# Gate and up of an FFN stage by seven block products instead of eight, with the weights' sums streamed from DRAM

## What was changed

Two blocks of 512 tokens are taken as a pair. For each 128 gate columns and the same 128 up columns, [gate; up] x [block 0, block 1], with the contraction of 512 cut in two halves of 256, is a 2 x 2 by 2 x 2 product of blocks, made by the Strassen-Winograd form: 7 products of 4 matmuls each (2 weight tiles, 2 parts of x) in place of 8. Sums of weight blocks (S1 to S4) are built by GpSimd in the attention blocks, written to a DRAM tensor w_var [12, 128, 1792], and read back in a ring of three slots, one slice each, for every pair. Sums of x blocks (T1 to T4) are formed by VectorE out of PSUM after the transposes and split in high and low parts by ScalarE and GpSimd. Products that share a sum accumulate in one bank, which ScalarE copies out between them. Down makes two halves of 6 slices each: the first after the seventh slice, the second at the end of the pair. The bound above which a fallback path runs (EXACT) goes from 2^12 to 2^10; the weights here stay under it.

```diff
+    A21, A22, A11, A12, S1, S2, S3, S4 = range(8)
+    B11, B21, B22, T1, T2, T3, T4, B12 = range(8)
+        set_a, set_b, set_c = (0, 5), (1, 3), (2, 4)
...
+            def keep(n, j, more):                       # SyncE, attention stage
+                sp.wait_ge(var_built, 2 * n - 1 + j)
+                sp.dma_start(var_f[n - 1, j], stage[:, A22:, ...]).then_inc(var_out, 16)
+            def load_w(i):
+                sp.dma_start(ring[:, i % 3]..., w_var[i % MH]).then_inc(w_in[i % 3], 16)
+            def pair(p):
+                for m in range(MH):
+                    i = MH * p + m
+                    sp.wait_ge(p3_full, i + 1)
...
+                    if i + 3 < MH * NP:
+                        load_w(i + 3)
...
+                    if p > 0 and m == 0:
+                        load_rows(p)                    # acc <- x_mid, 2 x 1 MB
+                    if p + 1 < NP and m == 3:
+                        sp.wait_ge(xb_full, nth(TURNED, p, B21))
+                        for j in range(2):
+                            load_x2(p + 1, j)           # x2 <- x_mid, 2 x 1 MB
...
+            def block(n, ahead, first=False):           # GpSimd, attention stage
                 probabilities(n, 0)
                 x_scale(n + 1)
                 x_low_t(n + 1, (0, 1))
                 probabilities(n, 1)
                 x_low_t(n + 1, (2, 3))
                 probabilities(n, 2)
+                build(n, 0, first)                      # 2 copies of 128x512 int32, 4 sums of 128x256
                 probabilities(n, 3)
+                if ahead:
+                    rstd1(n + 2)
+                build(n, 1)
...
+                for m in range(MH):                     # ScalarE, pair
+                    i = MH * p + m
+                    snap1(i)                            # a1 <- bank, after P1
+                    if m:
+                        tanh2(i - 1)
+                        tanh1(i - 1)
+                    snap2(i)                            # a2 <- bank, after P1 + P6
+                    if m:
+                        h_high(i - 1, 0)
+                    snap3(i)                            # a3 <- bank, after P1 + P6 + P7
+                    if m:
+                        h_high(i - 1, 1)
...
+                for m in range(MH):                     # VectorE, pair
+                    i = MH * p + m
+                    if m:
+                        gate2(i - 1)                    # c22 = P5 + a3
+                    if m == HH + 1:
+                        first_half(p, more)             # results, next pair's stats2 and normalise2
+                    upper1(i)                           # c11 = P2 + a1
+                    if m:
+                        silu2(i - 1)
+                        silu1(i - 1)
+                        hidden1(i - 1)
+                        upper2(i - 1)                   # c12 = P5 + P3 + a2
+                        hidden2(i - 1)
+                    if p == 0 and m < HH or p == NP - 1 and m >= HH:
+                        largest_gu(i)                   # reduce_max over 128 x 1024
...
+            def strassen(i, bank, w, v, full, start):   # TensorE
+                if i % MH == 0:
+                    xv_low_ready(pe, i // MH, v)
+                terms = [(ring[:, i % 3, w - A22, k, :], xv[:, v, a, k, :]) for k in range(KH) for a in range(2)]
+                for j, (stat, mov) in enumerate(terms):
+                    last = nc.tensor.matmul(psum[:, bank, :], stat, mov, start=start and j == 0, ...)
+                last.then_inc(full, 1)
+            def p1(i):
+                if i >= 2:
+                    pe.wait_ge(silu1_done, i - 1)
+                pe.wait_ge(w_in[i % 3], 16 * (i // 3 + 1))
+                strassen(i, set_a[i % 2], A11, B11, p1_full, True)
...
+            def p6(i):
+                pe.wait_ge(a1_done, i + 1)
+                strassen(i, set_a[i % 2], S2, T2, p6_full, False)
...
+            def p7(i):
+                pe.wait_ge(a2_done, i + 1)
+                strassen(i, set_a[i % 2], S3, T3, p7_full, False)
+            def p4(i):
+                pe.wait_ge(a3_done, i + 1)
+                strassen(i, set_a[i % 2], A22, T4, p4_full, False)
+            def p3(i):
+                pe.wait_ge(c22_done, i + 1)
+                strassen(i, set_c[i % 2], S4, B22, p3_full, False)
...
+                for m in range(MH):                     # TensorE, pair
+                    i = MH * p + m
+                    p1(i)
+                    p2(i)
+                    if m:
+                        p4(i - 1)
+                    p6(i)
+                    if m:
+                        p3(i - 1)
+                    p5(i)
+                    p7(i)
+                    if m == HH:
...
+                        for t in range(PT):
+                            down(p, 0, t)
+                if more:
+                    turn(p + 1, B11)                    # transposes of the next pair's x-hat
+                    turn(p + 1, B12)
+                p4(last)
+                p3(last)
+                down(p, 1, 0, range(HH - 1))
+                down(p, 1, 1, range(HH - 1))
...
+                down(p, 1, 0, range(HH - 1, HH))
+                down(p, 1, 1, range(HH - 1, HH))
+                if more:
+                    turn(p + 1, B22)
+                    turn(p + 1, B21)
+                for t in range(2, PT):
+                    down(p, 1, t)
```

More of the change, by code:

```diff
@@ L126, in flamingo_gated_block @@
         with ExitStack() as a1:
[L127 to L130, removed]
+            stage = sb("stage", [P, 8, KH, P], f32r, a1)
         with ExitStack() as a2:
             wide_gu = sb("wide_gu", [P, KD, 2, HID], f32, a2)
-        w_gu = sb("w_gu", [P, KD, 2 * HID], f32r)
+        with ExitStack() as a3:
+            xv = sb("xv", [P, 7, 2, KH, TB], f32r, a3)
@@ L244, in flamingo_gated_block @@
         wide_hid, wide_down, wide_result = sem("wide_hid"), sem("wide_down"), sem("wide_result")
[L245 to L264, removed]
+        out_done = sem("out_done")
         def v_places():
@@ L286, in too_wide, with nth, xv_low_ready, xv_parts @@
             return eng.value_load(wide[0:1, 0:1], min_val=0, max_val=1) == 1
[L288 to L297, removed]
+        TURNED, FORMED = (B11, B12, B22, B21), (T1, T2, T3, T4)
+        HI_ORDER, LO_ORDER, XB_ORDER = (B11, T1, B21, T2, T3, T4, B22), (T1, T3, T2, T4), (B11, B21, B22)
+        def nth(order, q, j):
+            return len(order) * q + order.index(j) + 1
+        def xv_low_ready(eng, q, j):
+            if j in XB_ORDER:
+                eng.wait_ge(xb_lo, nth(XB_ORDER, q, j))
+            else:
+                eng.wait_ge(xv_lo, nth(LO_ORDER, q, j))
+        def xv_parts(j):
+            return xv[:, j, 0], xv[:, j, 1], xy[:, j, 1]
+        def pair_of(bank):
+            return psum[:, bank:bank + 2, :]
         block = ctx.enter_context(nc.Block())
@@ L330, in spread_rstd, with load_x2, fetch, residual @@
                 sp.dma_start(rsb[:, :], rs_row[n].unsqueeze(0).to_broadcast([P, TB])).then_inc(rsb_in, 16)
-            def load_mid(n, slot):
-                sp.dma_start(x2[:, slot], mid_f[n]).then_inc(x2_in[slot], 16)
-            def residual(n, first=False, spread=False, ahead=False, between={}, mid_after=None):
+            def load_x2(q, j):
+                sp.dma_start(x2[:, j * TT:(j + 1) * TT, :], mid_f[2 * q + j]).then_inc(x2_in[j], 16)
+            def fetch(n, j):
+                sp.dma_start(raw[:, j, 0], gate_f[n - 1, j]).then_inc(raw_in[j], 16)
+                sp.dma_start(raw[:, j, 1], up_f[n - 1, j]).then_inc(raw_in[j], 16)
+            def keep(n, j, more):
+                sp.wait_ge(var_built, 2 * n - 1 + j)
+                sp.sem_inc(sp_passed, 1)
+                sp.dma_start(var_f[n - 1, j], stage[:, A22:, :, :].bitcast(f32).rearrange("p v k h -> p (v k h)"))\
+                    .then_inc(var_out, 16)
+                if more:
+                    fetch(n + 1, j)
+            def load_w(i):
+                sp.dma_start(ring[:, i % 3].bitcast(f32).rearrange("p v k h -> p (v k h)"), w_var[i % MH])\
+                    .then_inc(w_in[i % 3], 16)
+            def residual(n, first=False, spread=False, ahead=False, keeps=((), ())):
                 for t in range(TT):
@@ L344, in residual @@
                     load_x(n + 2)
-                for i in between.get(-1, []):
-                    fetch(i)
+                for more in keeps[0]:
+                    keep(n - 1, 1, more)
                 for t in range(TT):
@@ L349, in residual @@
                     sp.dma_start(mid_f[n - 1, :, t, :], x_res[:, t, :]).then_inc(mid_out[t], 16)
-                    for i in between.get(t, []):
-                        fetch(i)
                     if ahead and t == 1:
                         load_xs(n + 2)
-                    if mid_after == t:
-                        sp.wait_ge(s1_full, 4 * NB)
-                        load_mid(0, 0)
+                for more in keeps[1]:
```

(232 more changed lines are left out.)

478 lines of the change are left out of this document (303 added, 175 removed).

## What the kernel has to compute

```python
# x [2, 2048, 512] f32, ctx [2, 77, 512]; 16 heads of 32; weights of the FFN are int32 in -127..127, HIDDEN = 1536
x = x + tanh(g_xattn[0]) * xattn(layernorm(x), ctx, ctx, Wq, Wk, Wv, Wo)
x = x + tanh(g_ffn[0])   * ffn(layernorm(x), w_gate, w_up, w_down)

def ffn(x, w_gate, w_up, w_down):      # wg, wu, wd = the integers / 127
    gate = einsum('bsd,hd->bsh', x, wg)
    up   = einsum('bsd,hd->bsh', x, wu)
    return einsum('bsh,dh->bsd', silu(gate) * up, wd)
```

## The kernel as it stood

| | |
|---|---|
| time, median of 3 | 936.83 us |
| profiled execution, its own time | 934.25 us |
| its span in the trace | 932.0 us |
| TensorE matmuls busy | 899.7 us, 97% |
| VectorE | 514.3 us, 55% |
| ScalarE | 349.9 us, 38% |
| GpSimd | 316.1 us, 34% |
| DMA | 65.83 MB, mean 71 GB/s |
| chain that ended last | PE 84%, POOL 4%, DVE 4%, SPq 3%, issue 2%, ACT 2% |
| granted TensorE clock, mean | 0.996 of full |

### One profiled run, no edit

One profiled execution on the slowest core, in us unless ns is written; L12 is line 12 of the kernel. 1 busy time (PEld: TensorE's weight loads), 2 busy tenths in 40 slices (PEclk: granted clock), 3 DMA queues, 4 the chain that ended last, 5 costly groups with the idle time before them and its releaser, 6 DMA issues.

```text
span 932.0 us, 12820 instructions
## 1 busy us (share of the span) xinstructions
PE 899.7 (97%) x4281; PEld 745.7 (80%) x4281; DVE 514.3 (55%) x918; ACT 349.9 (38%) x999; POOL 316.1 (34%) x273
## 2 busy tenths in 40 slices
PE   5979999999999999999999999999999999999997
PEld 3757888888888887788888888888888888888886
DVE  4767867777776758587255244254262352442641
ACT  3565565556565657353033022122132131231230
POOL 5456544626272624134033032042141131231230
PEclk9989999999999999999999999999999999999999
DMA  6433424251421236730200200200100200100001
GB/s 218 125 99 107 136 65 133 76 166 49 144 79 68 79 102 195 233 115 1 71 19 12 79 0 11 79 0 23 68 0 23 68 0 34 56 0 34 12 0 47
DMA packets 48704, 65.83 MB, mean 71 GB/s; under 512 B 7328, under 2 KB 20128, under 8 KB 48672
## 3 DMA queue, kind: packets, MB, share of 16 engines
q1 hardware_dynamic: 48384, 65.41, 21.7%
q10 hardware_dynamic: 288, 0.00, 0.0%
HBM read 48.29 MB, written 16.79 MB: 70 GB/s over the span
## 4 chain that ended last, share of the span: by engine, by line
PE 84%; POOL 4%; DVE 4%; SPq 3%; issue 2%; ACT 2%; DMA 1%; POOLq 0%; ACTq 0%; DVEq 0%
PE psum L1183 61%; PE psum L1412 19%; POOL xs L488 3%; PE psum L1217 3%; SPq L378 2%; PE psum L1203 2%; POOL e L502 1%; DVE pT L828 1%; DMA wq_stage<-wq_t 1%; ACT pT L633 1%; DVE aT L844 1%; ACT aT L650 1%; ACT e L662 1%; DVE den L882 0%; SPq L310 0%
## 5 line engine op out<-in xcount | busy, mean ns | idle before, releaser
L1183 PE MATMUL psum<-xT,w_gu 128*128 128x512 f32 x1536 | 349.6, 389 | 0.0
L1183 PEld LDWEIGHTS psum<-xT,w_gu 128*128 128x128 f32 x1536 | 288.3, 188 | 59.9
L577 POOL TENSOR_TENSOR hT<-hid,hT 128x512 fp32r<-128x512 f32 x96 | 124.4, 1296 | 392.8 <-ACT hT L783 392.8
L778 ACT ACTIVATE th<-psum 128x512 f32<-128x512 f32 x96 | 57.5, 599 | 363.3 <-PE psum L1183 363.3
L1412 PE MATMUL psum<-w_d,hT 128*128 128x512 f32 x768 | 178.1, 391 | 0.0
L1412 PEld LDWEIGHTS psum<-w_d,hT 128*128 128x128 f32 x768 | 143.1, 188 | 29.1
L1068 DVE SCALAR_TENSOR_TENSOR th<-th,psum 128x512 f32<-128x512 f32 x96 | 66.0, 687 | 161.8 <-ACT th L778 161.1
L502 POOL TENSOR_TENSOR e<-e,rden 128x616 f32<-128x616 f32 x64 | 77.9, 1218 | 163.1 <-DVE rden L884 133.8
L1183 PE MATMUL psum<-xT,wq 128*128 128x512 f32 x384 | 96.4, 404 | 3.0 <-POOL xT L494 2.9
L1183 PE MATMUL psum<-wo,aT 128*128 128x512 f32 x384 | 95.9, 399 | 0.0
L1082 DVE SCALAR_TENSOR_TENSOR x<-psum,gate_ffn,x 128x512 f32<-128x512 f32 x32 | 24.0, 751 | 123.9 <-PE psum L1412 123.9
(11 more groups left out here) (81 smaller groups left out, 778.8 us busy)
## 6 DMA issues: line engine op xcount, KB each, us to landing
x_ln<-x SPq DMA_DIRECT2D x32, 256.0 KB, 4.6
x_res<-x SPq DMA_DIRECT2D x32, 256.0 KB, 3.9
x_mid<-x_res SPq DMA_DIRECT2D x32, 256.0 KB, 2.1
x<-x_mid SPq DMA_DIRECT2D x8, 1024.0 KB, 5.6
out<-x SPq DMA_DIRECT2D x32, 256.0 KB, 2.0
xs<-x_t SPq DMA_DIRECT2D x28, 256.0 KB, 3.4
raw<-w_gate_t SPq DMA_DIRECT2D x12, 256.0 KB, 3.5
raw<-w_up_t SPq DMA_DIRECT2D x12, 256.0 KB, 4.6
```

What stands on the lines that cost most here:

```text
L577: nc.gpsimd.tensor_tensor(hT[:, 1, m, :], hid[:, m % 2, :], hT[:, 0, m, :].bitcast(f32), ALU.subtract).then_inc(h_lo, 1)
L778: nc.scalar.activation(th[:, m % 2, :], psum[:, 2 * (m % 2), :], ACT.Tanh, scale=0.5 * W_SCALE)\
L1183: last = nc.tensor.matmul(dst, stat, mov, start=(j == 0), stop=(j == len(terms) - 1))
```

## Timing with the edit

Run time went down by 2.9%.

The changed kernel takes 907.52 us (median of 4 runs, 907.12 to 910.43) against 936.12 us (4 runs, 934.51 to 937.76): 28.6 us less, or 0.969 of the time before by the medians. Over all runs the ratio is put at 0.9705, 95% interval 0.968 to 0.973.

What follows compares the result with a forecast made beforehand. TensorE was taken to bound the FFN stage: 936.8 - 43.7 (matmuls) + 2 (weights' stream) + 3 (hand-overs) + 2 (end) + 1 (GpSimd's sums) - 1 (FFN entry) = 900, rounded down to 899 us. The range was 892 to 912 us.

Steps and rivals of the forecast that it cites:

- rounding them down to 899: Whole kernel: the terms were summed to 900 us and rounded down to 899 us.
- 192 matmuls fewer on the engine that bounds the FFN stage: Gate and up of the FFN stage: seven products for eight take away 192 of 1536 matmuls, 43.7 us.
- The slices fit around TensorE: FFN slices: 6.37 us of matmuls against VectorE 4.8 to 6.0, ScalarE 4.2, GpSimd 2.6 us; bank copies of 0.6 us hidden.
- The way to a slower kernel that was named: FFN slices: PE, ScalarE and VectorE passing banks costs 1 us in each of 48 slices, 947 us; chance of slower 0.06.
- The weights' stream: FFN loads: 0.92 MB a slice, 8.2 us from slot release to use; 2 us in all where x_mid megabytes intervene.
- Hand-overs and end: FFN stage: 1 us added at each of three hand-overs between pairs, and 2 us at the end.
- The attention stage: Attention blocks and FFN entry: 1 us added for GpSimd's sums, 1 us taken off for x-hat normalised earlier.
- GpSimd's sums: Attention blocks: building sums takes about 3.7 us in a gap of 5.03 us; 1 us added.
- the entry to the FFN stage: Start of the FFN stage: it waited 1.93 us for x-hat, which is normalised earlier now; 1 us taken off.
- both of GpSimd's: FFN slices: two GpSimd operations at 1.30 us each, 2.6 us a slice, fit beside TensorE's 6.37 us.

## Looking back

### Why the prediction was right, and where it was 8.5 us short

The measured 907.5 us lie inside the predicted range of 892 to 912 us, above the 899 us named; the kernel became 28.6 us faster, where 37.8 us were forecast (936.8 less 899). The forecast's own terms add up to 900.1 us, so 1.1 us of the 8.5 come from rounding them down to 899 without a reason.

**The main cause: 192 matmuls fewer on the engine that bounds the FFN stage.** Before, TensorE was busy for 535.2 of that stage's 540.0 us, and 192 matmuls of gate and up took 43.69 us. The prediction took 0.2276 us for each of the 192 that seven products save, 43.7 us. The FFN stage fell from 540.0 to 505.8 us. That this is the matmuls and not something beside them was tried: with one product of four matmuls computed twice in each slice, on TensorE alone, an undisturbed pair of blocks took 134.8 instead of 124.0 us, 0.224 us for each added matmul, and the kernel 945.5 us. That is 8.6 us above the kernel before (936.8 us): what the rest of the change costs when the saved matmuls are put back.

**The slices fit around TensorE: right.** The prediction held that the work of VectorE and ScalarE fits into a slice's 28 matmuls and that a copy of 0.6 us hides behind products. In the trace after, the slices follow each other every 6.4 us (42.97 us for 188 matmuls), and TensorE waited for a copy of ScalarE for 1.5 us in the whole stage. The way to a slower kernel that was named, 1 us lost in every slice to the passing of banks, didn't come about.

**The weights' stream: half of the mechanism, and too cheap.** The prediction allowed 2 us where megabytes of x_mid come between the weights. One such place, in the first pair, cost 3.6 us of waiting, and the slice behind it took 8.1 instead of 6.4 us, at a granted clock of 0.80 from 443.3 to 451.4 us: 5.4 us. Two loads of 1 MB for the accumulator had been issued one microsecond ahead of the weights of the seventh slice, which took 9.5 us to land. The prediction had also left out that the queue's issuing engine itself can be held up: SyncE stood for 7.4 us in front of those two loads, until GpSimd had converted the down weights, and the weights of the seventh slice were issued late too. With these loads and the next pair's issued one slice later the slice's weights were issued 1.5 us sooner, counted from the stage's first matmul, and landed in 4.4 us, and the kernel took 903.3 us, 4.2 us less. This repair takes away both causes together; their shares stay open.

**Hand-overs and end: a little too dear.** 3 us were set for three hand-overs between pairs and 2 us for the end; the waits were 0.25 us at each hand-over and 1.2 us at the end, 3.0 us less in all.

**The attention stage: this step failed.** The prediction gave it 1 us for GpSimd's sums and took 1 us off at the entry to the FFN stage, because x-hat is normalised earlier. The first half held: six blocks in which GpSimd builds sums took 258.2 us, before 258.6, although a set of sums took GpSimd 4.2 us and not the 3.7 estimated. The second half looked at the wait that goes (1.9 us) and not at where the work went. For the first pair, four of VectorE's statistics, its eight normalisations and one subtraction, 8.2 us in all, now stand inside the last attention block, whose VectorE was busy for 25.3 of 31.1 us before and for 33.6 of 40.3 us after. TensorE waited for the normalised x there for 3.3 us, and the granted clock behind these waits was 0.81. That block grew by 9.2 us, and the part behind it shrank by 1.0 us. With the statistics one block earlier and the normalising on GpSimd the block took 33.6 us and the kernel 902.2 us, 5.3 us less; the statistics cost 1.6 us in their new place.

**The balance.** In this step the prediction was 8.2 us off, or 6.5 us when the 16 transposes are taken off that only moved there from the FFN stage (1.7 us). The weights' stream was 3.4 us too cheap and a wait of 0.8 us for ScalarE in the third pair had no term. Against this, hand-overs and end were 3.0 us too dear and GpSimd's sums 1.4 us. With the 1.1 us of rounding this makes 7.4 of the 8.5 us; the rest is assigned to nothing. That no more was missed is in part luck: errors of both signs cancel.

With both repairs the kernel took 896.75 us, 40.0 us less than before: the two losses add. In its trace the FFN stage is 41.3 us shorter than before, the last attention block 2.6 us longer (1.7 of them the moved transposes), the part behind it 1.6 us shorter, the six blocks ahead of it 1.4 us longer with the statistics in them, and the start 2.7 us longer.

What stays open: the profiled execution after also lost 3.0 us before the first attention block's products of pT and V. The same place lies between 79.4 and 81.6 us in four variants of the changed kernel and at 78.9 us in the one trace of before. Part of it is the clock: from 72 to 82 us it was 0.83 in the changed kernel and in the variant at 81.6 us, where 12 matmuls of 128x512 took 4.2 and 4.1 us instead of 3.0, and 1.00 in the other three and before. Why it fell in two of the five, and whether the rest is the kernel or the spread of single executions, no run told.

### What to carry to other kernels

Where one engine is busy for 99% of a stage, work taken off it is worth its own rate, and the question is what the change puts elsewhere. Count the work that moves into each block, engine by engine, and compare it with that engine's free time in that very block: "done earlier" is not free when 8 us of work go into a block whose VectorE has 6 us left. For a stream through a single queue, ask at each load what was issued just ahead of it, and what its issuing engine waits for before that, not only whether the stream's average rate fits.

### What the runs showed of the hardware

- A GpSimd subtraction of 128 x 512 float32 took 1.30 us in one place and 1.81 us in another of the same slice. The timeline of the kernel after shows what VectorE did meanwhile, and in the last two lines one of three places where the order was the other way round:

```profile
561.99 0.69 DVE L1332 TENSOR_TENSOR c<-c,th 128x512 f32<-128x512 f32 x1
562.03 1.81 POOL L680 TENSOR_TENSOR hT<-th,hT 128x512 fp32r<-128x512 f32 x1 [3.01 <-ACT hT L937]
...
564.06 1.30 POOL L680 TENSOR_TENSOR hT<-c,hT 128x512 fp32r<-128x512 f32 x1 [0.23 <-ACT hT L937]
```

```profile
497.88 1.29 POOL L680 TENSOR_TENSOR hT<-th,hT 128x512 fp32r<-128x512 f32 x1 [3.01 <-ACT hT L937]
498.19 1.52 DVE L1332 TENSOR_TENSOR c<-c,th 128x512 f32<-128x512 f32 x1 [0.46 <-DVE c L1325]
```

The long one began 0.04 us after a VectorE product of two SBUF operands (0.69 us); beside the short one VectorE ran a sum that reads PSUM. Where GpSimd began first, it took its 1.29 us, and VectorE's product took 1.52 instead of 0.69 us. By section 1, Specifications, of the Trainium skill's page "GPSIMD Engine Reference", GpSimd shares its SBUF interfaces with VectorE and meets contention from VectorE instructions with two SBUF inputs; this trace agrees: whichever of the two came second took longer, GpSimd by 0.5 us, VectorE by 0.8 us. The prediction had 1.30 us for both of GpSimd's. TensorE waited for GpSimd's part of h for 0.7 us in all.

- Normalising a tile of 128 x 512 float32 in SBUF took VectorE 0.54 us (median) and GpSimd 2.08 us. It paid all the same to put it on GpSimd in the last attention block, which had the time.

- After the wait of 3.64 us the granted clock of TensorE was 0.80 of 2.4 GHz over the next 8 us, a mean of its two levels, 1.2 and 2.4 GHz; in the last attention block it was 0.81 from 370 to 378 us, in which TensorE waited for 0.69 and 2.62 us. With these waits taken away it was 1.00 in both places. In the first case the slower clock added 1.7 us to a wait of 3.6 us.
